# Two-layer graph kernel: the relation tiles' rows turned by VectorE in 32x32 blocks from four quarter gathers, and the edge weights gathered in the first attention

### What is the reference?

```python
h = jnp.maximum(_layernorm(x, axis=-1), 0.0)
x = x + gat2(h)                     # attention of 8 heads x 128, ReLU, attention of 1 head x 768
h = jnp.maximum(_layernorm(x, axis=-1), 0.0)
# relational layer, h: 1250 x 768, 20000 edges (src, dst, type), 34 relations
seg = edge_type * n + dst
agg = jax.ops.segment_sum(h[src], seg, num_segments=N_REL * n)
cnt = jax.ops.segment_sum(ones, seg, num_segments=N_REL * n)
mean = agg.reshape(N_REL, n, -1) / jnp.maximum(cnt, 1.0).reshape(N_REL, n, 1)
h1 = jnp.einsum('rni,rio->no', mean, W_rel) + h @ W_root + b_rgcn
xw = h1 @ W_gcn
norm = dinv[src] * dinv[dst]
out = jax.ops.segment_sum(xw[src] * norm[:, None], dst, num_segments=n)
out = out + xw * (dinv * dinv)[:, None] + b_gcn
x = x + out
```

### What does the change do?

- The 176 gathers of the edge weights move from the relation stage to the block of the first attention; their wait moves there too.
- Each relation tile is gathered with four indirect DMAs instead of one. Transfer a gives partition p the quarter p div 32 (192 of the 768 columns, 768 bytes) of the row that stands at place 32a + p mod 32 of the tile, so that a turn within 32x32 blocks completes the turn of 128x128 blocks. `row_at` holds four tables of indices, made from `rtab` with 17 small transfers through DRAM and five VectorE operations. The first two tiles are gathered ahead of the loop.
- TensorE's six transposes for each relation tile are gone. VectorE turns the tile with one `transpose` of 128x768 in 32x32 blocks, from SBUF to PSUM (`turn`), two tiles ahead of the product; it stands between `rest` and `split`.
- h is stored in an order of columns in which the quarters are contiguous: ten stores whose ScalarE operation writes quarters (`rows_out`; tiles 4 to 6 in two operations).
- ScalarE writes each node tile a second time in its natural order (`natural`), for the ten turns of the node tiles, which stay on TensorE.
- The read-back of node tiles 1 to 6 from DRAM is gone.

```diff
@@ -68,6 +68,7 @@
     msg_dram = dram("msg_dram", (REL_TILES * P, DIM))
+    rtab_rows = dram("rtab_rows", (P, REL_TILES + 2))

@@ -800,6 +801,12 @@
             with nc.Block() as block:
+                @block.gpsimd
+                def _(pool):
+                    groups = pool.value_load(n_groups[0:1, 0:1], min_val=GROUPS_MIN, max_val=GROUPS)
+                    walk(pool, groups, range(WALKS), inv_count, weight_at, weight, s_wload)
+                    walk_done(pool, groups, s_wload)
+
                 @block.sync
@@ -1306,9 +1313,27 @@
             brow = CT[:, 0:2, DIM:DIM + DIM // 2]
-            later = [None] * BATCH[1][0] + [CT[:, NT - KD:NT, DIM:DIM + P]] * BATCH[1][1]
-            h_out = [later[j] or CT[:, 0:KD, j * P:(j + 1) * P] for j in range(BATCH[2][0])]
-            h_out += [acc[:, j, :].rearrange("p (k n) -> p k n", n=P) for j in range(BATCH[2][0], NT)]
+            h_out = [CT[:, 4 * (j // 2):4 * (j // 2) + 4, j % 2 * 192:j % 2 * 192 + 192] for j in range(BATCH[1][0])]
+            h_out += [CT[:, 2:NT, DIM:DIM + 96]] * BATCH[1][1]
+            h_out += [CT[:, 2 + q // 2 * 4:6 + q // 2 * 4, DIM + q % 2 * 192:DIM + q % 2 * 192 + 192] for q in range(BATCH[2][1])]
+            h_rows = [CT[:, 0:KD, 384:384 + P]] + [acc[:, j, :].rearrange("p (k n) -> p k n", n=P) for j in range(1, NT)]
+            WRITTEN = ["q0", "n0"] + [f"q{j}" for j in range(1, BATCH[2][0])] + ["n1", "n2", "n3"]
+            WRITTEN += [f"q{j}" for j in range(BATCH[2][0], NT)] + [f"n{j}" for j in range(4, NT)]
+
+            def written(what, j):
+                return WRITTEN.index(what + str(j)) + 1
+
+            quarter = sb("quarter", [P, 1])
+            ROWS_IN = REL_TILES + 2
+            QUARTER = DIM // 4
+            row_at = [rtab[:, 0:ROWS_IN], region_p[:, 3072:3072 + ROWS_IN],
+                      CT[:, NT - 1, 1024:1024 + ROWS_IN], region_p[:, 12544:12544 + ROWS_IN]]
+            tables_moved = moves[0] + 17
+            h_quarters = h_dram.rearrange("n (b c) -> (n b) c", b=4)
+
+            def by_quarter(ap):
+                return ap.rearrange("p (k b c) -> p b k c", b=4, c=32)
+
             wparts = over("wparts", "CT", 0, [P, 2, NT * NP])
@@ -1376,8 +1401,8 @@
                     def store(j):
-                        sp.wait_ge(s_hb, j + 1)
-                        sp.dma_start(h_dram[j * P:(j + 1) * P, :].rearrange("p (k n) -> p k n", n=P), h_out[j]).then_inc(s_hs[j % 2], 16)
+                        sp.wait_ge(s_hb, written("q", j))
+                        sp.dma_start(h_dram[j * P:(j + 1) * P, :].rearrange("p (q n) -> p q n", q=8 if BATCH[1][0] <= j < BATCH[2][0] else 4), h_out[j]).then_inc(s_hs[j % 2], 16)

@@ -1388,6 +1413,8 @@
                     sp.dma_start(ct_dram, CT[:, :, :].rearrange("p k d -> p (k d)")).then_inc(s_cto, 16)
+                    sp.dma_start(rtab_rows, rtab[:, 0:ROWS_IN]).then_inc(s_moved, 16)
+                    all_moved(sp, 1)
                     for j in range(BATCH[1][0]):
@@ -1400,13 +1427,14 @@
                     sp.wait_ge(s_used2, UNITS)
-                    sp.dma_start(acc[:, 1, :], h_dram[P:2 * P, :]).then_inc(s_wr[0], 16)
-                    stored(BATCH[2][0])
-                    sp.dma_start(acc[:, 2:BATCH[2][0], :], h_dram[2 * P:BATCH[2][0] * P, :].rearrange("(j p) c -> p j c", p=P)).then_inc(s_wr[1], 16)
+                    for a in range(4):
+                        for b in range(4):
+                            sp.dma_start(row_at[a][32 * b:32 * b + 32, :], rtab_rows[32 * a:32 * a + 32, :]).then_inc(s_moved, 16)
                     sp.dma_start(brow, vector_row(brg, DIM).rearrange("p (k n) -> p k n", k=2)).then_inc(s_biases, 16)
...
                         store(j)
+                    all_moved(sp, 16)
                     with sp.Fori(1, RELATIONS) as r:
@@ -1417,36 +1445,23 @@
                     walk(pool, groups, range(S_SECOND, WALKS), slot_table, slot_at, slot_of, s_sld)
-                    walk(pool, groups, range(W_SECOND), inv_count, weight_at, weight, s_wload)
                     walk_done(pool, groups, s_sld)
...
                         pool.wait_ge(s_tn, NT + 1 + t)
-                        pool.indirect_dma_start(gx[t % 2], None, h_dram,
-                                                bass.IndirectOffsetOnAxis(rtab_i[:, t:t + 1], 0)).then_inc(s_gx[t % 2], 16)
-
-                    def weights(t0):
-                        c = t0 // WALK
-                        with pool.If(groups > c * (WALK // GT)):
-                            if t0 % WALK == 0 and c >= 2:
-                                pool.wait_ge(s_wload[c % 2], c // 2 * (16 * WALK))
-                            for t in range(t0, t0 + W_PAIRS):
-                                pool.indirect_dma_start(weight[:, t:t + 1], None, inv_count,
-                                                        bass.IndirectOffsetOnAxis(weight_at[:, t:t + 1], 0)).then_inc(s_wload[c % 2], 16)
+                        for a in range(4):
+                            pool.indirect_dma_start(gx[t % 2][:, a * QUARTER:(a + 1) * QUARTER], None, h_quarters,
+                                                    bass.IndirectOffsetOnAxis(row_at[a].bitcast(i32)[:, t:t + 1], 0)).then_inc(s_gx[t % 2], 16)

...
                     gather(0)
-                    at = W_SECOND * WALK
+                    gather(1)
                     for i in range(TL // 2):
                         with pool.If(tiles > i * 2):
-                            gather(i * 2 + 1)
                             gather(i * 2 + 2)
-                        if at < DST_TILES:
-                            weights(at)
-                            at += W_PAIRS
-                    walk_done(pool, groups, s_wload)
+                            gather(i * 2 + 3)

@@ -1472,8 +1487,19 @@
                             act.wait_ge(s_hs[(j - 1) % 2], 16 * ((j + 1) // 2))
-                        nc.scalar.activation(h_out[j], x2[:, j, :].rearrange("p (k n) -> p k n", n=P), ACT.Relu, bias=nmr2[:, j:j + 1],
-                                             scale=rstd2[:, j:j + 1]).then_inc(s_hb, 1)
+                        if j == BATCH[2][0]:
+                            for u in range(2):
+                                act.wait_ge(s_hs[u], 16 * ((j + 1 - u) // 2))
+                        source = by_quarter(x2[:, j, :])
+                        if BATCH[1][0] <= j < BATCH[2][0]:
+                            halves = h_out[j].rearrange("p (b g) n -> p b g n", g=2)
+                            pieces = [(halves[:, :, g, :], source[:, :, 3 * g:3 * g + 3, :]) for g in range(2)]
+                        else:
+                            pieces = [(h_out[j], source)]
+                        for to, of in pieces:
+                            last = nc.scalar.activation(to.rearrange("p b (k c) -> p b k c", c=32), of, ACT.Relu, bias=nmr2[:, j:j + 1],
+                                                        scale=rstd2[:, j:j + 1])
+                        last.then_inc(s_hb, 1)

@@ -1494,6 +1520,10 @@
                         nc.scalar.copy(root_parts[k][1], root_parts[k][0]).then_inc(s_whi, 1)
+
+                    def natural(j):
+                        nc.scalar.activation(h_rows[j], x2[:, j, :].rearrange("p (k n) -> p k n", n=P), ACT.Relu,
+                                             bias=nmr2[:, j:j + 1], scale=rstd2[:, j:j + 1]).then_inc(s_hb, 1)

@@ -1509,19 +1539,29 @@
                             rows_out(*ROWS[n])
+                            if ROWS[n][0] == 0:
+                                natural(0)
                         high(n)
...
                             move(-NT, 0)
+                    act.wait_ge(s_used2, UNITS)
+                    for j in range(1, 4):
+                        natural(j)
                     move(1 - NT, 1)
+                    move(2 - NT, 0)
                     root(len(BATCH) - 1)
...
                         rows_out(j, len(BATCH) - 1)
+                    natural(4)

...
                     for j in range(1, NT):
-                        move(j + 1 - NT, (j + 1) % 2)
+                        if j > 1:
+                            move(j + 1 - NT, (j + 1) % 2)
+                        if 1 < j < NT - 3:
+                            natural(j + 3)
                         if j == 1:
@@ -1546,7 +1586,9 @@
                     v.memset(x2[:, NT - 1, :], 0.0).then_inc(s_pad, 1)
-                    v.tensor_copy(rtab_i, rtab[:, :])
+                    link(v.tensor_scalar(quarter[:, :], pidx[:, :], 32.0, None, ALU.is_ge))
+                    for first_part in (64.0, 96.0):
+                        link(v.scalar_tensor_tensor(quarter[:, :], pidx[:, :], first_part, quarter[:, :], ALU.is_ge, ALU.add))
                     v.tensor_copy(vhi[:, :, DIM:], ones[:, 0:2 * NT].rearrange("p (j c) -> p j c", c=2))
@@ -1618,6 +1660,12 @@
                         last.then_inc(s_wlo, 1)
+
+                    def turn(t, n, u):
+                        dve.wait_ge(s_gx[u], n)
```

(28 more changed lines are left out.)

### What does the profiler show before the change?

How to read it: one execution, slowest core, us unless ns; L and a number is a source line. 1 busy time by engine, 2 the same in 40 slices (tenths; PEclk the granted TensorE clock), 3 DMA queues, 4 the chain that set the end, 5 groups by cost and what they waited for, 6 DMA issues and landing times. The chain is left out here.

```text
span 2399.9 us, 45673 instructions
## 1 busy us (share of the span) xinstructions
PE 2233.2 (93%) x14259; PEld 1811.1 (75%) x14304; DVE 1427.7 (59%) x2090; ACT 701.2 (29%) x1000; POOL 693.6 (29%) x677
## 2 busy tenths in 40 slices
PE   6989999488888989999999999999999997999999
PEld 4666654488856777788888888888888884555788
DVE  8789979999967877534444444444444432343331
ACT  4257621255531135322222222222222210000121
POOL 0000000000017477234444444442111115777100
PEclk9999999799998999999999999999999998999999
DMA  5000011111024542435666555556555547889114
GB/s 174 1 2 0 0 47 45 67 45 45 23 56 179 200 181 75 156 119 185 198 214 211 190 197 184 200 201 220 192 197 184 196 152 288 302 273 310 64 43 121
DMA packets 134239, 343.93 MB, mean 143 GB/s; under 512 B 26487, under 2 KB 51618, under 8 KB 134040
## 3 DMA queue, kind: packets, MB, share of 16 engines
q1 hardware_dynamic: 77754, 164.21, 19.9%
q0 software_dynamic: 36512, 123.96, 15.9%
q10 hardware_dynamic: 19902, 54.81, 5.9%
HBM read 253.35 MB, written 89.56 MB: 143 GB/s over the span
## 5 line engine op out<-in xcount | busy, mean ns | idle before, releaser
L1736 PE MATMUL PS<-wparts,own 128*128 x2448 | 445.1, 340 | 0.0
L1736 PE MATMUL PS<-wparts,shared 128*128 x2448 | 441.7, 338 | 0.0
L182 POOL DMA_INDIRECT slot_of<-slot_table,slot_at x176 | 190.3, 1081 | 785.0 <-DMA slot_table<-region_x 702.0
L1736 PEld LDWEIGHTS PS<-wparts,own 128*128 128x128 f32 x2448 | 375.8, 188 | 49.6
L1736 PEld LDWEIGHTS PS<-wparts,shared 128*128 128x128 f32 x2448 | 373.8, 188 | 48.0
L1624 DVE COPY CT<-PS 128x768 f32<-128x768 f32 x136 | 129.9, 955 | 235.5 <-PE PS L1736 230.9
L1900 PE MATMUL PS<-mg,hotd 128*128 128x512 f32 x704 | 231.3, 492 | 10.5 <-DMA mg<-msg_dram,slot_of 6.6
L975 PE MATMUL PS<-region_h,region_x 128*128 128x129 f32 x1600 | 197.4, 284 | 30.8 <-DVE region_x L931 30.6
L975 PEld LDWEIGHTS PS<-region_h,region_x 128*128 128x128 f32 x1600 | 189.2, 197 | 38.7 <-issue 22.0
L1425 POOL DMA_INDIRECT edges<-h_dram,rtab x69 | 88.0, 1276 | 446.6 <-PE PS L1703 439.8
L1900 PEld LDWEIGHTS PS<-mg,hotd 128*128 128x128 f32 x704 | 135.3, 193 | 106.2 <-issue 90.2
(11 more groups left out here) (350 smaller groups left out, 3294.7 us busy)
## 6 DMA issues: line engine op xcount, KB each, us to landing
region_h<-in_L_gnn_W_rel_dram SPq DMA_DIRECT2D x34, 2304.0 KB, 12.8
msg_dram<-CT ACTq DMA_DIRECT2D x136, 384.0 KB, 2.4
msg_dram<-CT SPq DMA_DIRECT2D x54, 384.0 KB
region_p<-m_rows SPq DMA_DIRECT2D x16, 640.0 KB, 5.0
ct_dram<-CT SPq DMA_DIRECT2D x1, 6400.0 KB, 29.0
region_h<-ct_dram SPq DMA_DIRECT2D x10, 640.0 KB, 4.8
region_p<-in_L_gnn_W_dram SPq DMA_DIRECT2D x2, 3072.0 KB, 12.4
region_h<-uv_rows SPq DMA_DIRECT2D x8, 640.0 KB, 3.8
```

Of the source, the lines that this page charges most:

```text
L182: pool.indirect_dma_start(result[:, t:t + 1], None, table, bass.IndirectOffsetOnAxis(index[:, t:t + 1], 0)).then_inc(done[c % 2], 16)
L1736: last = nc.tensor.matmul(banks(PRODUCT[u], DIM)[:, a:a + w], g[u][:, k, :], w_[:, a:a + w], start=(k == 0 and n == 0), stop=(k == KD - 1 ...
```

### How fast was the old version?

| | |
|---|---|
| time, median of 3 runs | 2399.26 us (2398.96 to 2400.1) |
| profiled execution, own time | 2401.71 us |
| its span | 2399.9 us |
| PE busy | 2233.2 us (93%) |
| PEld busy | 1811.1 us (75%) |
| DVE busy | 1427.7 us (59%) |
| ACT busy | 701.2 us (29%) |
| POOL busy | 693.6 us (29%) |

### What was expected?

TensorE was taken to bound the relation stage. 78 us for the turns less 7 us for late tiles gave 71 us, so 2399 - 71 = 2328 us, with 2308 to 2375 us for 8 in 10.

### What happened to the run time?

New time over old: 0.9912, so faster.

| | before | after |
|---|---|---|
| time, median | 2399.68 us (2398.96 to 2401.72, 4 runs) | 2379.42 us (2376.27 to 2382.23, 4 runs) |
| ratio after / before | | 0.9912, 95% interval 0.9901 to 0.9924 |
| profiled execution, own time and span | 2401.71, 2399.9 us | 2376.96, 2375.2 us |
| PE busy | 2233.2 us | 2157.8 us |
| DVE busy | 1427.7 us | 1551.0 us |

The kernel became 0.9% faster, 20 us in the medians and 24.7 us between the two profiled spans; 71 us had been forecast. The times shown here as "before" are those measured together with the change; the experiments further down are compared with 19 executions of the kernel before, whose median is 2400.28 us.

A forecast was written before the change was run, and what follows sets the result against it.

The forecast's parts named there:

- What the turn is worth on TensorE: Relation stage: the turn takes 0.57 us of each 6.96 us tile; 136 turns are worth 78 us, all on the path.
- Late now and then, 7 us in all: Relation stage, loop of one gather buffer: now and then late with a split in VectorE's order; 0.05 us a tile, 7 us.
- VectorE's turn costs no time: Relation stage: a turn of 0.96 us makes VectorE's work 2.9 us a tile, 4.2 us with splits, against 6.39 us.
- GpSimd's four gathers: Relation stage: 1.3 us a gather on GpSimd, 5.2 us for a tile's four, below the 6.39 us left to a tile.
- The slower pace that was named as the way to a slower kernel: Relation stage: gathers issued at 1.55 us, VectorE's split added to the loop, 7.8 us a tile, about 2520 us; slower 0.09.
- The weights' gathers in the first attention: First attention: the weights' 229 us of gathers fit there, since GpSimd idles until 702 us.
- The steps around the node tiles, taken as even: Node tiles: the dropped read-back and the extra ScalarE work were taken to cancel, nothing won or lost.
- TensorE's clock, nothing expected: Relation stage: TensorE's granted clock is at nine tenths or more already, so nothing was expected from it.

### Why was the prediction wrong?

The forecast was 2328 us, with 2308 to 2375 us as its range; measured were 2379.42 us. The direction was right, and over two thirds of the expected gain did not come.

**The cause, outright.** Taking the transposes off TensorE gave back about 0.6 us for each of 136 relation tiles, 83 us in all. Some 57 us of that went into a new wait: at 32 weight splits, one for nearly every relation, a product starts about 1.8 us late. The wait belongs to a chain through VectorE and ScalarE that was already there: copy of a product, its store, cast of the next tile, split of the weights (5.1 us on VectorE), copy of the next product, its store, cast, rest. It takes 14.36 us in the changed kernel, and each step waits for the one before because of the data it needs or because it stands behind it in its engine's order. In the kernel before the same chain took about 14.1 us, and TensorE needed 14.43 us for the two products and three turns in that time, so the chain was hidden with 0.3 us to spare; two products alone take 12.6 us. With only the store moved behind the next tile's cast, the changed kernel took 2324.1 us and the wait was gone; the same reordering of the kernel before gave 2399.91 against 2400.28 us, nothing. The page *PSUM — Partial Sum Buffer* of the Trainium skill (Engine vs sequencer instructions) says that the queues of ScalarE and VectorE are strictly first in, first out. The trace agrees: the cast at 1410.07 us used a tile turned by 1402.79 us, the buffer that it writes was free once the product that read it had ended at 1404.1 us, and ScalarE sat idle for 4.22 us with the other tile's store ahead of this cast.

**What the turn is worth on TensorE: right.** TensorE's six transposes for each tile were to give back 78 us, read from the time between the start of a turn and that of the product. The products without a wait came 6.32 us apart instead of 6.93, which is 83 us over 135 steps.

**Late now and then, 7 us in all: the step that failed.** The term was an allowance of 0.05 us a tile for a gather buffer that is refilled late when the split stands in VectorE's order; measured were some 57 us, from another loop. The forecast added up VectorE's busy time for each tile (4.2 us of 6.39) and took the average for room. It did not follow what the split pushes back in order: copy, store, cast, rest. The trace of the kernel before had both numbers, the copy at 1417.10 us, right behind the split, and the `rest` at 1419.56 us, ending 0.6 us before its product.

**VectorE's turn costs no time: right, in part by luck.** It took 0.98 us where 0.96 had been taken from the copy of the same shape. With it left out the kernel took 2376.4 us, 3 us less and within the spread of the runs, and the late product stayed as late (it starts 7.98 us behind the product ahead of it, against 8.00 us): VectorE's part of the split needs ScalarE's first cast of it, which ends at about 1403.0 us, and the turn ends at 1402.8. The forecast had only the sum of VectorE's busy time; that the turn falls just ahead of that cast's end it had not looked at. The page *VectorE: DVE Perf Modes* of the Trainium skill says that VectorE turns blocks of 32x32, each by itself, and not a whole 128x128 (The three transpose paths). It advises TensorE for a 128x128 transpose whose result may stand in PSUM (Rules for kernel authors). Here the gather placed the blocks, so that the limit to 32x32 cost four gathers a tile and no time on the path. With VectorE's turn the kernel took 2379.42 us, and 2324.1 us once the store was moved, against 2399.68 us with TensorE's; the measurement decides against the advice for this kernel.

**GpSimd's four gathers: right that they fit.** They are issued 1.25 us apart, 5.0 us a tile, and neither TensorE nor VectorE waited for one. The slower pace that was named as the way to a slower kernel (1.55 us apart) came in this stage only while the split ran, where an issue took 1.36 us and the next one followed 1.66 us after its start. They are near the edge: with the store moved and the late product gone, VectorE waited 55.6 us in all for gathered rows.

**The weights' gathers in the first attention: right.** They were to take 229 us; they took 278 us (321.7 to 599.7 us), and still were over before the end of that stage, whose last transposes began at 688.4 us instead of 689.2.

**The steps around the node tiles, taken as even: nearly right.** The first relation product began at 1048.5 us instead of 1046.8, so all that stands ahead of the relation stage cost 1.7 us.

**TensorE's clock, nothing expected: right but for one product.** The mean granted clock was 0.971 against 0.972. Once, behind a wait of 1.76 us at 1736.80 us, the granted clock was 0.79 over the next 8 us, that is part of the time at the 1.2 GHz level, and the product took 8.11 us instead of 6.5. With one transpose instead of six in the kernel before, this happened behind five of its 32 waits; ahead of the first of them TensorE had idled 1.87 us. That kernel took 2400.64 us, no less than before, although nothing had been added to VectorE or GpSimd. About 0.4 us of its longer wait, a later start of ScalarE's split, stays unexplained. *TensorE: Matmul & The Clock Gate* of the Trainium skill (HAM oscillation — how this bites in real kernels) tells of a matmul kernel whose TensorE waits for a DMA between its tiles and starts every next tile throttled. The windows of these two runs show the same fall, but only behind some of the waits; which ones it follows is open, since a wait of 1.86 us had none behind it.

### What carries over to other kernels?

Before work is taken off the engine that bounds a stage, follow the longest chain through the others across the tiles with extra work, from the end of one product to the start of the one it gates, and compare it with what the bounding engine will have left to do: averages of busy time hide it. A chain that just fits shows as a wait of nearly nothing and takes back whatever is gained beyond it. Where it binds, look first for an operation that stands in an engine's order ahead of a more urgent one without need; here moving one DMA issue was worth 55 us, after being worth nothing.

### What was not expected of the hardware?

- An indirect gather of 128 rows takes GpSimd 0.94 us whether a row has 3,072 or 768 bytes; with the pause behind it that is 1.25 us. While VectorE ran the split's three subtractions (both inputs in SBUF, 128x1536, 1.75 us each), the same issue took 1.36 us, and each of the three issues from 1404.65 us on ended 0.8 us after one of the subtractions did. That one waits for the other was not tested.
- VectorE's transpose of 128x768 float32 in 32x32 blocks from SBUF to PSUM took 0.98 us, next to 0.96 us for a copy of the same size from PSUM.
- With one transpose instead of six in the kernel before, the granted clock was 0.79 over the 8 us behind five waits of 1.79 to 1.90 us, and stayed at 1.00 behind the 27 others, of 1.59 to 1.86 us. In the changed kernel it was 0.79 behind one wait of 1.76 us, and 1.00 behind three others of 1.75 us.
